# Opening of a routed attention and expert kernel reordered: query weights and x first, keys between the query parts, spare matmuls ahead

## The diff under test

The loads go out in the order query weights, x, ctx, key weights, rows of x, mask, value weights, tables, early mask, second ctx, more rows of x, output weights, second x. TensorE begins with 14 matmuls of a tile of ones whose product nobody reads, then column sums, the routing scores, query parts 0 and 1, the routing counts, the key projection, query part 2, the transposes of the keys (now into another bank, pT), query part 3. The scores of tile 0 come ahead of the matmul that sums the early mask.

VectorE centres the query weights ahead of the routing and the low parts of the key weights; it makes two of the four low parts of the first x. The low part of the value weights goes from VectorE (one instruction) to GpSimd (four). The maximum over the early mask comes right ahead of the first softmax steps, the flag after them, and the moments of the second tile come after the first row sums. On GpSimd the 1/std of the second tile now follows the low part of the second x and still precedes the first product with the reciprocal sums. ScalarE casts the output weights after the first exponential instead of amid the query copies.

```diff
+        WARM = 14
...
+        first_xt_lo_ready = sem("first_xt_lo_ready")
...
             def load_xt(g):
...
+                if g == 1:
+                    sp.wait_ge(first_xt_lo_ready, 2)
...
             def load_x(t):
...
             def load_w(raw, w, loaded, c):
...
+            for c in range(KC):
+                load_w(wq_raw, wq, wq_loaded[c], c)
+            load_xt(0)
...
             for c in range(KC):
...
-            load_xt(0)
-            for c in range(KC):
-                load_w(wq_raw, wq, wq_loaded[c], c)
-            load_ctx(1)
...
-            load_x(1)
...
+            load_ctx(1)
+            load_x(1)
...
+            for k in range(2):
+                pool.wait_ge(xt_hi_ready, k + 1)
+                pool.tensor_tensor(h.xt_lo[:, k, :], h.xt_raw[:, k, :], h.xt_hi[:, k, :].bitcast(F32), ALU.subtract)\
+                    .then_inc(xt_lo_ready, 2)
...
-            xt_low(0)
-            ctx_low(1)
...
+            pool.wait_ge(w_hi_ready["v"], 1)
+            for c in range(KC):
+                ins = pool.tensor_tensor(w_lo["v"][:, c, :], wv_raw[:, c * DM:(c + 1) * DM],
+                                         w_hi["v"][:, c, :].bitcast(F32), ALU.subtract)
+            ins.then_inc(w_lo_ready["v"], 1)
...
+            ctx_low(1)
+            xt_low(1)
...
-            xt_low(1)
...
-                    src = pS[r, 1, 512:1024].rearrange("p (c s k) -> p c s k", c=KC, s=2)
+                    src = (pS[r, 1, 512:1024] if g else pT[r, 0, :]).rearrange("p (c s k) -> p c s k", c=KC, s=2)
...
-            ctx_high(0)
-            for c in range(KC):
-                w_high("k", wk_raw, wk_loaded[c], c)
-            k_copy(0)
...
             for c in range(KC):
...
-            kt_copy(0)
-            ctx_high(1)
+            ctx_high(0)
+            for c in range(KC):
+                w_high("k", wk_raw, wk_loaded[c], c)
+            q_copy(0, 0)
...
-            q_copy(0, 0)
-            act.wait_ge(wo_loaded, 16)
-            act.copy(w_hi["o"][:].rearrange("p c n -> p (c n)"), wo_raw[:]).then_inc(w_hi_ready["o"], 1)
...
+            k_copy(0)
...
+            ctx_high(1)
+            kt_copy(0)
...
+            act.wait_ge(wo_loaded, 16)
+            act.copy(w_hi["o"][:].rearrange("p c n -> p (c n)"), wo_raw[:]).then_inc(w_hi_ready["o"], 1)
...
-            for c in range(2):
-                low_part("k", wk_raw, c)
...
-            for c in range(2, KC):
-                low_part("k", wk_raw, c)
+            dve.wait_ge(wq_summed, 1)
+            for c in range(KC):
+                part = wq_raw[:, c * DM:(c + 1) * DM]
+                dve.scalar_tensor_tensor(part, pT[:, 0, :], -1.0 / DM, part, ALU.mult, ALU.add).then_inc(wq_centred, 1)
+            for c in range(KC):
+                low_part("q", wq_raw, c)
+            for k in range(2, KC):
+                dve.wait_ge(xt_hi_ready, k + 1)
+                dve.tensor_tensor(h.xt_lo[:, k, :], h.xt_raw[:, k, :], h.xt_hi[:, k, :].bitcast(F32), ALU.subtract)\
+                    .then_inc(first_xt_lo_ready, 1)
...
-            dve.wait_ge(wq_summed, 1)
             for c in range(KC):
-                part = wq_raw[:, c * DM:(c + 1) * DM]
-                dve.scalar_tensor_tensor(part, pT[:, 0, :], -1.0 / DM, part, ALU.mult, ALU.add).then_inc(wq_centred, 1)
-            for c in range(KC):
-                low_part("q", wq_raw, c)
+                low_part("k", wk_raw, c)
+            moments(0)
...
-            dve.wait_ge(mask_loaded, 16)
-            dve.tensor_reduce(early[:], mask_early[:].rearrange("p k n -> p (k n)").bitcast(U32), AX.X, ALU.max)\
-                .then_inc(early_max, 1)
-            moments(0)
-            moments(1)
...
-            low("v", wv_raw)
+            dve.wait_ge(mask_loaded, 16)
+            dve.tensor_reduce(early[:], mask_early[:].rearrange("p k n -> p (k n)").bitcast(U32), AX.X, ALU.max)\
+                .then_inc(early_max, 1)
+            mask_scores(0)
...
-            mask_scores(0)
...
+            moments(1)
...
             def project_k(g):
...
-                dst = free_bank(0, 3 * g)
+                dst = free_bank(0, 3 * g if g else 1)
...
             def transpose_k(g):
-                dst = free_bank(1, 4 * g)
-                pe.wait_ge(q_drained[0], 3 * g + 1)
+                dst = free_bank(1, 4 * g) if g else pT[:, 0, :]
+                pe.wait_ge(q_drained[0], 3 * g + 1 if g else 2)
...
             def project_q(g, m):
...
-                dst = free_bank(m % 2, (3 * g + 1, 4 * g + 1, 3 * g + 2, 4 * g + 2)[m])
+                dst = free_bank(m % 2, (3 * g + 1, 4 * g + 1, 3 * g + 2, 4 * g + 2)[m] if g else (0, 0, 2, 1)[m])
...
-                        pe.wait_ge(xt_lo_ready, k + 1)
+                        if k < 2:
+                            pe.wait_ge(xt_lo_ready, 2 * (k + 1))
+                        else:
+                            pe.wait_ge(first_xt_lo_ready, k - 1)
...
-            project_k(0)
-            pe.wait_ge(rv, 3)
-            for n in range(2):
-                mm = pe.matmul(pA[:, n, 0:NE], pe_sb[:, n * P:(n + 1) * P], sgn[:, 2, :], start=True, stop=True)
-            mm.then_inc(rp, 1)
-            transpose_k(0)
+            pe.wait_ge(ones_set, 1)
+            for n in range(WARM):
+                pe.matmul(pT[:, 1, 0:P], ones[:], ones[:], start=True, stop=True)
...
             for c in range(KC):
...
+            pe.wait_ge(rv, 3)
+            for n in range(2):
+                mm = pe.matmul(pA[:, n, 0:NE], pe_sb[:, n * P:(n + 1) * P], sgn[:, 2, :], start=True, stop=True)
+            mm.then_inc(rp, 1)
+            project_q(0, 0)
+            project_q(0, 1)
...
-            for m in range(KC):
-                project_q(0, m)
+            project_k(0)
+            project_q(0, 2)
+            transpose_k(0)
+            project_q(0, 3)
...
+            scores(0)
...
-            scores(0)
...

```

## The computation

```python
# x (32, 256, 512), ctx (32, 256, 512), key mask (32, 256, 256), 16 heads of 32
x = x + mha(layernorm(x), ctx, ctx, Wq, Wk, Wv, Wo, pad, mask)   # masked softmax, output product
idx = argmax(pe @ sign(sigs).T)      # one of 8 experts for each of the 256 positions
x = x + (layernorm(x) @ W[idx].T + b[idx])
```

## Where the time went without the edit

| | before |
|---|---|
| profiled execution, us | 950.56 |
| span, us | 948.8 |
| mean granted TensorE clock | 0.982 |
| busy us (share): TensorE | 877.3 (92%) |
| VectorE | 726.4 (77%) |
| GpSimd | 641.3 (68%) |
| ScalarE | 432.0 (46%) |
| chain that ended last, by engine | PE 80%; DVE 8%; issue 4%; SPq 3%; POOL 2% |
| chain from 0 to 60 us, largest lines | PE pS L1429 12.2%; DVE s L1281 8.5%; DMA wk_raw 6.2%; DVE s L1272 6.0%; PE pT L1534 5.8%; DVE early L1382 5.6% |

### Profiler output for the unedited kernel

One profiled execution on the slowest core, in us unless ns is written; L12 is line 12 of the kernel. 1 busy time (PEld: TensorE's weight loads), 2 busy tenths in 40 slices (PEclk: granted clock), 3 DMA queues, 4 the chain that ended last, 5 costly groups with the idle time before them and its releaser, 6 DMA issues.

```text
span 948.8 us, 16909 instructions
## 1 busy us (share of the span) xinstructions
PE 877.3 (92%) x5416; PEld 699.1 (74%) x5417; DVE 726.4 (77%) x1028; ACT 432.0 (46%) x761; POOL 641.3 (68%) x833
## 2 busy tenths in 40 slices
PE   5999999999999999999999999999728888899886
PEld 4778887887888788788878878887516666677664
DVE  5999878888887878888788888879857666566654
ACT  5545554564555456455545645555461221112111
POOL 3687767587676858667676766764674666676664
PEclk9999999999999999999999999999978999999999
DMA  9513243325324232532424243222886777778773
GB/s 345 178 35 95 95 135 90 124 67 158 103 88 137 88 124 68 158 105 87 137 87 124 68 157 96 95 83 64 292 260 202 228 233 241 238 241 250 246 232 113
DMA packets 123124, 141.59 MB, mean 149 GB/s; under 512 B 16129, under 2 KB 89377, under 8 KB 120993
## 3 DMA queue, kind: packets, MB, share of 16 engines
q1 hardware_dynamic: 111296, 104.69, 35.5%
q0 software_dynamic: 11360, 35.66, 11.7%
q10 hardware_dynamic: 384, 0.21, 0.1%
HBM read 90.18 MB, written 51.90 MB: 150 GB/s over the span
## 4 chain that ended last, share of the span: by engine, by line
PE 80%; DVE 8%; issue 4%; SPq 3%; POOL 2%; DMA 1%; ACT 1%; DVEq 0%; ACTq 0%; POOLq 0%
PE pS L1429 26%; PE pA L1429 18%; PE pA L1710 16%; PE pS L1487 7%; PE pA L1510 6%; PE pT L1498 5%; SPq L1612 3%; PE pS L1455 1%; POOL wf_hl L310 1%; DVE y L1674 1%; DVE s L1281 1%; DMA xq<-x_scratch 1%; DVE wf_hl L310 1%; DVE row L1277 1%; DVE s L1272 1%
## 5 line engine op out<-in xcount | busy, mean ns | idle before, releaser
L1710 PE MATMUL pA<-wf_hl,x_hi 128*128 x560 | 144.3, 401 | 44.9 <-DVE y L1674 22.1
L1710 PEld LDWEIGHTS pA<-wf_hl,x_hi 128*128 128x128 f32 x560 | 105.6, 191 | 75.3 <-issue 54.5
L1272 DVE TENSOR_TENSOR s<-pS,bias 128x1024 f32<-128x1024 f32 x64 | 77.9, 1217 | 80.6 <-PE pS L1487 77.0
L1651 ACT CAST x_hi<-x2t 128x512 fp32r<-128x512 f32 x70 | 43.4, 621 | 182.2 <-PE pA L1710 107.9
L1632 POOL DMA_INDIRECT out_dram<-y,scatter_rows x70 | 78.9, 1127 | 66.7 <-DVE y L1674 52.0
L1060 POOL TENSOR_TENSOR s<-s,row 128x1024 f32<-128x1024 f32 x64 | 121.7, 1902 | 2.6 <-DVE row L1292 2.6
L1176 ACT CAST ot_hi<-pA 128x512 fp32r<-128x512 f32 x64 | 37.6, 588 | 178.1 <-PE pA L1510 178.1
L1429 PE MATMUL pA<-wo_hi,ot_hi 128*128 128x512 f32 x256 | 108.8, 425 | 5.9 <-DVE ot_lo L1296 5.9
L1036 POOL TENSOR_SCALAR y_mom<-y_mom 128x1 f32<-128x1 f32 x64 | 13.8, 216 | 147.5 <-DVE y_mom L1312 146.1
L1281 DVE SCALAR_TENSOR_TENSOR s<-row,s 128x1024 f32<-128x1024 f32 x64 | 106.2, 1659 | 2.2
L1429 PE MATMUL pS<-xt_hi,wq_hi 128*128 128x512 f32 x256 | 104.9, 410 | 2.3 <-DVE wq_lo L1332 2.3
(11 more groups left out here) (126 smaller groups left out, 1921.2 us busy)
## 6 DMA issues: line engine op xcount, KB each, us to landing
xq<-x_scratch SPq DMA_DIRECT2D x280, 64.0 KB
xt_raw<-in_x_t SPq DMA_DIRECT2D x16, 1024.0 KB, 6.7
x<-in_x SPq DMA_DIRECT2D x64, 256.0 KB, 3.3
y_scratch<-y_biased SPq DMA_DIRECT2D x64, 256.0 KB, 2.1
x_scratch<-y_normal SPq DMA_DIRECT2D x64, 256.0 KB, 2.8
wf_hl<-in_wf SPq DMA_DIRECT2D x8, 1024.0 KB, 9.6
ctx_raw<-in_ctx_t SPq DMA_DIRECT2D x32, 128.0 KB, 3.0
mask_early<-in_mask SPq DMA_DIRECT2D x1, 1536.0 KB, 11.3
```

What stands on the lines that cost most here:

```text
L1272: dve.tensor_tensor(h.s_sb[:, t % h.c, :].rearrange("p (h k) -> p h k", h=H), pS[:, 0, :].rearrange("p (h k) -> p h k", h=H), h.bias[:, t ...
L1710: return pe.matmul(pA[:, r % 2, :], rows[:, r % 2, c * P:(c + 1) * P], w, start=first, stop=last)
```

## Measured

Change in run time: +0.36%.

The change made the kernel slower. It took 952.8 us (median of 14 runs, 951.19 to 955.37) beside 949.75 us for the kernel before in the same comparison (14 runs). The ratio is 1.0036, with a 95% interval of 1.0026 to 1.0047, so 2.5 to 4.5 us were lost.

The account below looks back on a forecast made before the run. The prediction took VectorE to bound the opening: the first softmax step 4.9 us earlier, half of that lead not passed on, so 948.95 - 3.4 = 945.5 us, with a range of 942.6 to 948.5 us.

Parts of the forecast that it names:

- The first query matmul near 13 us, 6.5 us earlier: Opening, TensorE: with query weights and x loaded first, column sums at about 8 us, first query matmul some 6.5 us earlier.
- VectorE sets the pace: Opening: TensorE waits 2.32 us for VectorE's low parts; VectorE then has hardly a gap until the first softmax step at 34.61 us.
- The first softmax step at about 29.7 us: End of the opening, VectorE: instructions added up, with the 3.35 us maximum still in line, bring this step 4.9 us earlier.
- The lower clock costs TensorE some 1.6 us, but VectorE bound there, so keeping it up adds little: Opening, 20 to 25 us: a clock of 0.66 costs TensorE some 1.6 us, with little to gain as VectorE bound.
- Half of the lead is lost to GpSimd's late 1/std: GpSimd's first product waits for late moments and a 1/std, about 2.4 us together; second row sums about 3.3 us earlier.
- A lead carried into the loop should last: Tile loop: the tiles behind the opening are a tight chain, so a lead should last to the end.
- The strongest other side: Opening: GpSimd's added work delays the value projection, slows VectorE and starts the loop later: 950.5 us; no separate chance given.

## Afterwards

### Why the prediction was wrong

The prediction was 945.5 us, with a range of 942.6 to 948.5. The kernel took 952.8 us, beside 949.75 for the kernel before: slower by 0.36% (0.26 to 0.47%).

**The main cause.** The change took work that had filled TensorE's idle time and put it on the path, and added a longer stretch at the lower clock, and so TensorE became the last engine of the opening, the stretch ahead of the tile loop. Before, the key projection (from 7.16 us, 4.5 us long, mostly at the lower clock) and the transposes of the keys ran while the query weights were still arriving (issued from 4.0 us on, their parts took 7.5 to 8.1 us to land), and the routing counts ran before the query parts could start. After, the query parts start 5.96 us earlier, but the way from the first query matmul to the routing match takes 20.14 us (13.83 to 33.97) instead of 12.63 us (19.79 to 32.42). The 7.51 us between are, from the rows:

| on TensorE's path, after | us |
|---|---|
| key projection, 12 matmuls at 0.23 | 2.8 |
| routing counts (23.21 to 24.24) | 1.0 |
| key transposes (30.77 to 31.12) | 0.35 |
| wait for VectorE's low part of x | 0.85 |
| wait for ScalarE's copy of the keys | 0.7 |
| longer stretch at the lower clock (12 matmuls instead of 7 at 0.43 start to start instead of 0.23) | about 1.1 |
| the rest: slower first matmuls behind the waits | 0.7 |

Minus 5.96 this leaves +1.55 us. A wait of 0.65 us for ScalarE's last query copy, queued behind 2.56 us of key copies, less the matmul for the early mask (0.33 us) that stood in that place before, brings it to +1.94 us at the first scores (35.28 us instead of 33.34). The first softmax step follows 1.27 us behind them in both kernels, so it is +1.94 us too (36.55 instead of 34.61), and the lag carried through the tiles: 2.20 to 2.22 us at the transposes of each of the tiles 1 to 62.

The run that shows it: with 11 of those 12 matmuls left out, matmuls in the idle gap to hold the clock, the counts moved forward, and the early mask's sum moved behind the next key projection so that TensorE didn't stand for it, the kernel took 950.02 us beside 950.07, ratio 0.9999 (0.9987 to 1.0011) against 1.0036 (1.0026 to 1.0047), and the lag in the tiles was 0.09 us. All four edits are to TensorE's list alone. They were made together, and the left-out matmuls are work that the kernel before does too; how the time divides rests on the rows above. The one part measured by itself is the clock: with matmuls in the gap and nothing else the lag in the tiles was 0.93 us instead of 2.21. With two of the four edits, the left-out matmuls and the counts moved forward, the ratio stayed at 1.0033 (1.0017 to 1.0050); it fell only once the gap was filled and TensorE's wait for the early mask was gone as well.

**Step by step.**

- "The first query matmul near 13 us, 6.5 us earlier": right, 13.83 us and 5.96 us.
- "VectorE sets the pace", and so no sum for TensorE: this is the step that failed. The sum went along VectorE's list alone and charged TensorE's moved work nothing. In the changed kernel VectorE waits 1.18 us for TensorE at the first softmax step. Before the change the two were level there, as the step then came 1.27 us behind the scores as well, so a shorter list on VectorE alone had next to nothing to win. With the counts moved forward VectorE was done 1.92 us earlier, only waited longer (1.62 us), and the ratio was 1.0048: no gain.
- "The first softmax step at about 29.7 us": 36.55 us. VectorE's own part was mis-sized as well. Its maximum over the early mask, 3.35 us long and the last step ahead of the softmax, had to start at about 26.3 us for that and started at 32.02, 5.7 us later. VectorE waited 2.28 us for the routing counts, now behind two query parts. Three routing steps of 128x8 to 128x64 elements took 3.06 us beside GpSimd's new value weights' low parts, and 0.6 us without them. The query weights' low parts took 3.98 us beside GpSimd's work on x and ctx, instead of 2.49. The wait and the two excesses (2.5 and 1.5 us) come to 6.2 us, about the slip, though they may overlap in part. So even a free TensorE would not have brought the gain: with 11 key matmuls left out and nothing else, the scores came 2.11 us earlier, but the first softmax step only 0.17; TensorE then stood 2.19 us for VectorE's early maximum, its clock fell, and the ratio was 1.0047.
- "The lower clock costs TensorE some 1.6 us, but VectorE bound there, so keeping it up adds little": the condition held neither before, where TensorE was level, nor after. TensorE stood 4.05 us ahead of the query parts, and the clock was low from 14.3 to 20.8 us. The 14 matmuls of the change stand on the wrong side of that gap; without them the ratio was 1.0033 (1.0020 to 1.0046), the same. With 11 more in the gap the granted clock stayed at 1.00, the first softmax step came 0.93 us earlier, and the ratio was 1.0022 (1.0008 to 1.0037), an interval that overlaps the changed kernel's.
- "Half of the lead is lost to GpSimd's late 1/std": the wait is there, the loss is not. GpSimd's first product came 2.0 us behind VectorE's reciprocals (45.86 us), where it had come 0.1 us behind them (42.75), but TensorE reached the transposes that need it only at 48.29 us. The transposes of tile 1 stand 20.3 us behind the first softmax step before (34.61 to 54.94) and 20.6 us after. The forecast's own sum did not take half off either: it kept 3.3 to 3.4 us of 4.9.
- "A lead carried into the loop should last": the mechanism is right, and it carried a lag.
- The strongest other side named GpSimd's value weights and the late moments, at 950.5 us. The direction was that, and GpSimd did slow VectorE, but the engine that came last was TensorE, whose own moved work it didn't name.

**The rival in the loop's start.** The output weights' cast, 1.88 us, now stands ahead of ScalarE's copy of the values, and TensorE waits 1.71 us for that copy instead of 0.81. The first tile's transposes lag by 2.96 us (48.29 against 45.33), but the second tile's by 2.20 only, as they had waited 0.73 us for GpSimd before. From there the cast costs at most 0.3 us. It also stood in the run whose ratio was 0.9999. Moving it alone was not tried.

**What stays open.** The medians differ by 3.05 us, and the two profiled executions by 2.2 us from the loop's start to its end. The rest is not in the opening as profiled. Two things on record bear on it. What stands behind the start of tile 62's transposes, the expert blocks above all, took 268 to 274 us in the eight profiled executions, so it spreads more than the effect looked for. And the time goes with the granted clock over a whole execution: the changed kernel's seven executions at 0.976 had a median of 954.3 us and its six at 0.979 or above one of 952.1. By kernel, the median clock was 0.983 and 0.984 in the two with matmuls in the gap, as in the kernel before (0.983 to 0.985), and 0.976 to 0.980 in the five without. That the further microsecond is low stretches is likely and not shown, and neither is why kernels without matmuls in the gap would have more of them later on.

The Trainium skill ("TensorE: Matmul & The Clock Gate", Part 1) says that the array's clock follows how busy it has been lately, and that the number of matmuls at the lower clock when a kernel starts differs between runs of the same kernel. The runs here agree with the first: the granted clock from 10 to 20 us was 1.00 with matmuls in the gap and 0.71 with them ahead of it only. For a stretch inside the kernel they show something like the second: it ended at 17.3 us in one profile and at about 20.8 us in another, with the same list on TensorE up to there.

### What to carry to other kernels

When work is moved ahead of other work, add up the list of every engine between two points, not only of the one that bound before; what filled an idle stretch for nothing costs its full length where the engine has none. Matmuls meant to keep the clock up belong directly ahead of the work that is to run at it, across the last long wait. And before work is shifted from VectorE to GpSimd, look at what VectorE does at that moment: short dependent steps beside a long GpSimd instruction can lose more than the shifted work saved.

### What the runs showed of the hardware

Tiny VectorE instructions took as long as a GpSimd instruction beside them. In the changed kernel a cast of 128x8 elements took 1.21 us and a product of 128x64 took 1.26 us, at 25.25 and 26.50 us, with GpSimd running four 128x512 subtractions in 5.00 us:

```profile
22.67 5.00 POOL L1079 TENSOR_TENSOR wv_lo<-wv_raw,wv_hi 128x512 fp32r<-128x512 f32 x4 [3.91 <-ACT wv_hi L1214]
```

In the kernel before the same two, with GpSimd idle, are these lines of VectorE's timeline:

```profile
21.77 0.18 DVE L1369 CAST cnt<-cnt_i 128x8 f32<-128x8 int32 x1
21.98 0.23 DVE L1370 TENSOR_TENSOR cnt_upto<-cnt,choose 128x64 f32<-128x64 f32 x1
```

In all six further kernels that were run these two steps took 1.20 to 1.27 us beside the same GpSimd work. The Trainium skill ("SBUF — State Buffer", "SBUF: two separate sides") describes a port pair that VectorE and GpSimd lock in turn for a whole instruction, on VectorE's side for operations with two SBUF inputs and for those in a mode that uses two ports. The product, with two inputs, agrees with that. The cast has one input and was held as long; no run shows in which mode it ran.

The lower clock appeared behind waits of TensorE of 4.05, 2.75, 2.19 and 1.02 us, but the length of the last wait alone doesn't decide it. In the run with matmuls in the gap alone, waits of 2.02 and 1.77 us left the clock at 1.00. And the wait for ScalarE's copy of the values, ahead of the second group's key transposes, was 1.71 us in the changed kernel and 1.70 us without the 14 matmuls: the clock stayed up behind the first and fell behind the second, in the profiled executions. With one of twelve key matmuls the clock fell within 0.7 us of the end of a 2.19 us wait, so a saving on an engine that then waits can be paid back in clock.
